# Smaller first loads, matrices made on chip, one tanh for the first coefficients, and the V and G work moved through the level loop of a decoder layer

## The diff under test

1. The load of the mixing rows is replaced by a load `first` with mixing tiles 0 and 1, the small columns and a column `follows`; the second load keeps the own rows, A and mixing tile 2. The identity is made on GpSimd, and the predecessor matrix `prev` on ScalarE from the identity and `follows`; xx is now (1 - miu_x) x + miu_x x_last.
2. One junk product fewer. The projection for W is five products of 32 columns, one for each residue, which land side by side, and one tanh takes them all.
3. The decay's input is the added sum x5 instead of two accumulated products. Mixing tile 2 is normalised, transposed and projected later.
4. `kq0`, a copy of kq, is gone; the diagonal product `ruk` and its sums come right behind level 0. The coefficients and mixes of G and V go behind levels 1 to 3, the G and V products later in the loop, the second half of V behind the last level, and the last products of G between the two own tiles. ScalarE converts two experts' weights (`high(10, 12)`) behind the copies of y.

Hunks that only rename semaphores, allocate, renumber or lay out the host arrays are left out.

```diff
 PROJECTED = [(0, 1), (1, 3), (3, NS)]
-LN_MIX, LN_OWN, LN_X, LN_F = 0, MT, MT + NK, MT + 2 * NK
...
-EARLY, NEARLY = _offsets((("ident", P), ("shift", NS * SRC), ("A", NS * LR), ("cols", 12), ("own", NK * C)))
+FIRST, NFIRST = _offsets((("mix0", C), ("mix1", C), ("follows", MT), ("cols", 12)))
+EARLY, NEARLY = _offsets((("own", NK * C), ("A", NS * LR), ("mix2", C)))
 BLOCK = (0, 1, 1, 2, 2)
 COPY = (0, 0, 1, 0, 1)
...
             g.memset(neghalf[:], -0.5).then_inc(init_p, 1)
-            g.memset(xT[:, 0:1], 0.0).then_inc(init_p, 1)
+            g.memset(eye[:], 1.0).then_inc(ones_done, 1)
+            pool.wait_ge(ones_done, 1)
+            g.affine_select(eye[:], eye[:], [[-1, P]], ALU.is_equal, 0.0, base=0, channel_multiplier=1).then_inc(ident_done, 1)
             g.memset(hT[:], 0.0).then_inc(init_p, 1)
             def norm_rstd(n, first, tiles):
@@ -325,10 +335,11 @@
                 pool.wait_ge(ln_mv, first + tiles)
                 g.tensor_tensor(rstd[:, t], mv[:, t, 1], neghalf[:, t], ALU.pow).then_inc(ln_rstd, 1)
-            pool.wait_ge(init_p, 3)
-            norm_rstd(0, LN_MIX, 1)
-            norm_rstd(1, LN_MIX + 1, MT - 1)
+            pool.wait_ge(init_p, 2)
+            for k in range(2):
+                norm_rstd(k, LN_MIX[k], 1)
             norm_rstd(2, LN_OWN, NK)
+            norm_rstd(3, LN_MIX[2], 1)
...
@@ -344,7 +355,7 @@
                     kv = even(kq[:, tile(k)], h)
                     pool.wait_ge(lv[k], j + 1)
                     if j == 0:
-                        pool.wait_ge(kq0_done, 1)
+                        pool.wait_ge(ruk_done, 1)
                     if j > 0:
...
-            act.wait_ge(init_p, 3)
+            act.wait_ge(d_first, 16)
+            a.activation(keep[:], col["miu_x"], ACT.Copy, scale=-1.0, bias=1.0).then_inc(keep_done, 1)
+            act.wait_ge(ident_done, 1)
             for k in range(MT):
+                n = len(SLOTS[k]) * ROWS
+                a.activation(prev[:, k, 0:n], ident[:, 0:n], ACT.Copy, scale=EA["follows"][:, k:k + 1]).then_inc(prev_done, 1)
+            act.wait_ge(keep_done, 1)
+            def transposed(k):
                 act.wait_ge(mix_pe, k + 1)
                 n = len(SLOTS[k]) * ROWS
-                a.activation(xmT[:, k, 0:n], bank[k][:, 0:n], ACT.Copy).then_inc(mixT_done, 1)
+                a.activation(xmT[:, k, 0:n], MIX_T[k][:, 0:n], ACT.Copy, scale=keep[:]).then_inc(mixT_done, 1)
             def tanh_of(q, blocks=range(NS)):
                 s0, s1 = PROJECTED[q]
@@ -400,12 +417,16 @@
                 if NS - 1 in blocks:
                     last.then_inc(h_done, 1)
-            tanh_of(0)
+            transposed(0)
+            transposed(1)
+            act.wait_ge(init_p, 2)
+            act.wait_ge(h_pe, 1)
+            a.activation(hT[0:LR, 0, :].rearrange("m (t i) -> m i t", i=NS), bank[HB[0]][0:LR, 0:NS * SRC].rearrange("m (i t) -> m i t", i=NS),
+                         ACT.Tanh).then_inc(h_done, 1)
             tanh_of(1)
-            tanh_of(2, range(2))
             act.wait_ge(w1_pe, 1)
             a.activation(w1[:], bank[3][:, 0:S], ACT.Tanh).then_inc(w1_done, 1)
-            tanh_of(2, range(2, NS))
+            transposed(2)
             act.wait_ge(w2_pe, 1)
             a.activation(dec[:], bank[3][:, S:2 * S], ACT.Exp, bias=col["td_miu"]).then_inc(dec_done, 1)
@@ -413,8 +434,9 @@
             act.wait_ge(init_v, 2)
             for n in range(NH):
                 a.activation(rp[head(n), :, n, :], bank[4][head(n), 0:S].rearrange("p (k t) -> p k t", k=NK), ACT.Copy).then_inc(r_done, 1)
-            act.wait_ge(k_done, 1)
-            a.activation(kq0[:], kq[:], ACT.Copy).then_inc(kq0_done, 1)
+            tanh_of(2)
+            act.wait_ge(ds_pe, 1)
+            a.activation(dsum[:], bank[4][:, 0:NK * NH].rearrange("p (k n) -> p k n", k=NK), ACT.Copy).then_inc(ds_done, 1)
             act.wait_ge(d_post, 16)
             a.activation(wqc[:], W["wq"], ACT.Copy, accum_out=wq_mean[:, 0:1]).then_inc(wq_step, 1)
             act.wait_ge(wq_step, 1)
@@ -438,12 +460,9 @@
             a.activation(g1a[:], bank[7][:, 0:S], ACT.Tanh)
             a.activation(g1b[:], bank[7][:, S:2 * S], ACT.Tanh).then_inc(g1_done, 1)
             high(9, 10)
-            act.wait_ge(ds_pe, 1)
-            a.activation(dsum[:], bank[4][:, 0:NK * NH].rearrange("p (k n) -> p k n", k=NK), ACT.Copy).then_inc(ds_done, 1)
-            high(10, 12)
             act.wait_ge(v_pe, 1)
-            a.activation(vv[:], bank[5][:, 0:S].rearrange("p (k n) -> p k n", k=NK), ACT.Copy).then_inc(v_done, 1)
+            a.activation(vv[:], bank[5][:, S:2 * S].rearrange("p (k n) -> p k n", k=NK), ACT.Copy).then_inc(v_done, 1)
             for k in range(NK):
                 act.wait_ge(lv[k], 6)
@@ -454,14 +473,16 @@
             for k in range(NK):
                 act.wait_ge(lv[k], 7)
             a.activation(flat_at[0:HD, :, HD:P], scores(6)[0:HD], ACT.Copy).then_inc(at_act, 1)
-            act.wait_ge(g_pe, 1)
-            a.activation(gg[:], bank[7][:, 0:S], ACT.Copy).then_inc(g_done, 1)
             act.wait_ge(lv_last, 1)
             a.activation(at2[:], bank[0][:, 0:S].rearrange("p (n t) -> p n t", n=NH), ACT.Copy).then_inc(at_act, 1)
             for k in range(NK):
                 act.wait_ge(y_pe, k + 1)
                 a.activation(y[:, k], bank[Y[k]][:, 0:C], ACT.Copy).then_inc(y_done, 1)
+                if k == 0:
+                    act.wait_ge(g_pe, 1)
+                    a.activation(gg[:], bank[7][:, 0:S], ACT.Copy).then_inc(g_done, 1)
+            high(10, 12)
             for k in range(2):
...
-            mix = lambda t: xmix[:, t, :]
-            dve.wait_ge(d_xmix, 16)
+            mix = lambda k: lambda t: EA[f"mix{k}"]
+            dve.wait_ge(d_first, 16)
             dve.wait_ge(eps_set, 4)
-            row_stats(LN_MIX, mix(0))
-            row_stats(LN_MIX + 1, mix(1))
-            mean_variance(LN_MIX)
-            row_stats(LN_MIX + 2, mix(2))
-            for t in range(1, MT):
-                mean_variance(LN_MIX + t)
-            normed(0, LN_MIX, 1, mix)
+            for k in range(2):
+                row_stats(LN_MIX[k], EA[f"mix{k}"])
+            for k in range(2):
+                mean_variance(LN_MIX[k])
+            normed(0, LN_MIX[0], 1, mix(0))
             dve.wait_ge(d_early, 16)
-            moments(LN_OWN, NK, own)
-            normed(1, LN_MIX + 1, MT - 1, lambda t: mix(1 + t))
+            row_stats(LN_OWN, own(0))
+            normed(1, LN_MIX[1], 1, mix(1))
+            row_stats(LN_OWN + 1, own(1))
+            for t in range(NK):
+                mean_variance(LN_OWN + t)
...
                 per_slot = lambda ap: ap.rearrange("p (s q) -> p s q", s=n)
-                v.scalar_tensor_tensor(per_slot(xx[:, slots[0] * SRC:(slots[-1] + 1) * SRC]), per_slot(bank[3 + k][:, 0:n * SRC]),
+                v.scalar_tensor_tensor(per_slot(xx[:, slots[0] * SRC:(slots[-1] + 1) * SRC]), per_slot(MIX_D[k][:, 0:n * SRC]),
                                        col["miu_x"], per_slot(xmT[:, k, 0:n * ROWS])[:, :, 1:], ALU.mult, ALU.add).then_inc(xx_done, 1)
             mix_input(0)
+            mix_input(1)
+            row_stats(LN_MIX[2], EA["mix2"])
             normed(2, LN_OWN, NK, own)
-            mix_input(1)
-            mix_input(2)
+            mean_variance(LN_MIX[2])
             dve.wait_ge(own_pe, 1)
-            v.tensor_copy(xT[:, 1:], bank[6][:, 0:S]).then_inc(own_done, 1)
+            v.tensor_copy(xT[:], bank[6][:, 1:S + 1]).then_inc(own_done, 1)
             dve.wait_ge(own_done, 1)
-            dve.wait_ge(init_p, 2)
-            v.tensor_tensor(dx[:], xT[:, 0:S], xT[:, 1:], ALU.subtract).then_inc(dx_done, 1)
+            dve.wait_ge(before_done, 1)
+            v.tensor_tensor(dx[:], bank[6][:, 0:S], xT[:], ALU.subtract).then_inc(dx_done, 1)
             dve.wait_ge(dx_done, 1)
@@ -595,31 +619,29 @@
             def add_own(p):
                 dve.wait_ge(mixed_done, MIXED.index(p) + 1)
-                v.tensor_tensor(x5[:, p], mixed[:, p], xT[:, 1:], ALU.add).then_inc(x5_dve, 1)
+                v.tensor_tensor(x5[:, p], mixed[:, p], xT[:], ALU.add).then_inc(x5_dve, 1)
             mix_in(W_)
+            add_own(W_)
+            normed(3, LN_MIX[2], 1, mix(2))
             mix_in(R_)
             mix_in(K_)
+            mix_input(2)
             dve.wait_ge(d_gate, 16)
             by_head = lambda ap: ap.rearrange("p (n i) -> p n i", n=NH)
             v.tensor_reduce(wv_mean[:, 0, :], by_head(W["WvT"]), X, ALU.add).then_inc(wv_step, 1)
             dve.wait_ge(wv_step, 1)
             v.tensor_scalar(wv_mean[:, 1, :], wv_mean[:, 0, :], 1.0 / HD, None, ALU.mult).then_inc(wv_step, 1)
-            dve.wait_ge(wv_step, 2)
-            v.tensor_tensor(by_head(WvTc[:]), by_head(W["WvT"]), bc(wv_mean[:, 1, :], [C, NH, HD]), ALU.subtract).then_inc(wv_step, 1)
             dve.wait_ge(dec_done, 1)
             dve.wait_ge(k_pe, 1)
```

(194 more changed lines are left out.)

6 lines of the change are left out of this document (2 added, 4 removed).

## The computation

```python
def _L0_attn_ref(x, ...):                       # x: normalised, (8, 256, 128)
    x_last = jnp.concatenate([jnp.zeros_like(x[:, :1]), x[:, :-1]], axis=1)
    b_a = x_last - x
    xx = x + b_a * miu_x
    h = jnp.tanh(xx @ A).reshape(5, B * T, 32)
    miu = jnp.einsum('smk,skc->smc', h, Bp).reshape(5, B, T, C) + lam
    x5 = x[None] + b_a[None] * miu
    w_in, k_in, v_in, r_in, g_in = (x5[0], x5[1], x5[2], x5[3], x5[4])
    w = td_miu + jnp.tanh(w_in @ tdA) @ tdB
    k = k_in @ Wk.T * jnp.exp(jnp.minimum(w, 0.0))
    v = v_in @ Wv.T
    r = r_in @ Wr.T
    g = jnp.tanh(g_in @ Wg1) @ Wg2
    y = wkv6(r, k, v, w, u)        # state S <- S*exp(w_t) + k_t v_t; y_t = r_t (S + u k_t v_t)
    yn = ...                       # norm of y over each head, * gamma + beta
    return yn * g @ Wo.T
x = x + _L0_attn_ref(_layernorm(x), ...)
x = x + _L0_xattn_ref(_layernorm(x), ctx, mask, ...)
x = x + _L0_ffn_ref(_layernorm(x), ...)
```

## Where the time went without the edit

| | before |
|---|---|
| median of 3 runs | 65.23 us |
| profiled execution, its own time | 65.1 us |
| its span | 63.3 us |
| TensorE matmul busy | 58.7 us (93%) |
| VectorE busy | 45.2 us (71%) |
| ScalarE busy | 34.9 us (55%) |
| GpSimd busy | 26.5 us (42%) |
| share of TensorE in the chain that ended last | 85% |
| load of the mixing rows | 192.0 KB, 2.7 us from issue to landing |
| second load ("early") | 408.0 KB, 4.9 us from issue to landing |

### Its profile

The page is one execution under the profiler, slowest core; times in us unless marked ns, Lnnn a source line. Parts: engine busy times, 40 slices in busy tenths (PEclk is TensorE's granted clock), DMA queues, the critical chain, the costliest instruction groups (busy, mean ns, idle before and its releaser), DMA issues.

```text
span 63.3 us, 1304 instructions; the slowest of 8 cores (62.2 to 63.3 us)
## 1 busy us (share of the span) xinstructions
PE 58.7 (93%) x393; PEld 48.0 (76%) x393; DVE 45.2 (71%) x173; ACT 34.9 (55%) x106; POOL 26.5 (42%) x54
## 2 busy tenths in 40 slices
PE   4999999999969999999999997999999999999940
PEld 1334798785567978866579947999999999999930
DVE  4363893297999893788665555699999994958960
ACT  5200369998209999416996803298234848574200
POOL 6234400005936777489406670000000999985000
PEclk9999999999999999999999999999999999999999
DMA  0978589999999980000000000000000000000002
GB/s 0 180 109 336 128 149 250 276 279 309 259 288 329 346 307 31 0 0 0 5 0 0 0 0 10 0 0 0 0 0 0 0 0 16 0 0 0 0 0 83
DMA packets 2023, 5.84 MB, mean 92 GB/s; under 512 B 224, under 2 KB 608, under 8 KB 2016
## 3 DMA queue, kind: packets, MB, share of 16 engines
q1 hardware_dynamic: 2016, 5.76, 32.6%
HBM read 5.63 MB, written 0.13 MB: 91 GB/s over the span
## 4 chain that ended last, share of the span: by engine, by line
PE 85%; DVE 7%; issue 2%; POOL 1%; ACT 0%; DVEq 0%
PE ps L1130 13%; PE ps L893 12%; PE ps L962 6%; PE ps L1120 6%; PE ps L1119 6%; PE ps L1118 6%; PE ps L1087 5%; PE ps L1071 3%; PE ps L1079 3%; PE ps L1057 3%; PE ps L926 2%; PE ps L913 2%; PE ps L1045 1%; PE ps L1010 1%; POOL grs L363 1%
## 5 line engine op out<-in xcount | busy, mean ns | idle before, releaser
L356 POOL TENSOR_TENSOR wl<-wffn,wh 128x256 fp32r<-128x256 f32 x15 | 10.6, 742 | 14.0 <-DVE r_tw L818 11.0
L1130 PE MATMUL ps<-wffn,aa 128*128 128x128 f32 x72 | 10.5, 276 | 0.0
L513 ACT ACTIVATE sg<-ps 128x256 f32<-128x256 f32 x16 | 5.9, 384 | 7.1 <-PE ps L1120 7.0
L1118 PE MATMUL ps<-xfh,wh 128*128 128x256 f32 x30 | 9.6, 319 | 0.0
L1130 PEld LDWEIGHTS ps<-wffn,aa 128*128 128x128 f32 x72 | 9.3, 192 | 0.2 <-DVE aa L839 0.2
L893 PE MATMUL ps<-junk 128*128 128x512 bf16 x22 | 8.0, 529 | 0.9 <-DVE junk L547 0.9
L1120 PE MATMUL ps<-xfh,wl 128*128 128x256 f32 x30 | 8.5, 285 | 0.0
L1119 PE MATMUL ps<-xfl,wh 128*128 128x256 f32 x30 | 8.5, 283 | 0.0
L839 DVE TENSOR_TENSOR aa<-sg,ps 128x256 f32<-128x256 f32 (+1 forms) x17 | 6.7, 399 | 1.4 <-PE ps L1130 0.7
L856 DVE SCALAR_TENSOR_TENSOR xtok<-ps,r_tw,xtok 128x128 f32<-128x128 f32 x20 | 6.1, 345 | 0.8 <-PE ps L1130 0.8
L893 PEld LDWEIGHTS ps<-junk 128*128 128x128 bf16 x22 | 2.7, 127 | 4.6 <-issue 3.0
(11 more groups left out here) (194 smaller groups left out, 123.7 us busy)
## 6 DMA issues: line engine op xcount, KB each, us to landing
wffn<-in_wffn SPq DMA_DIRECT2D x6, 576.0 KB, 11.4
early<-in_early SPq DMA_DIRECT2D x1, 408.0 KB, 4.9
proj<-in_proj SPq DMA_DIRECT2D x1, 384.0 KB, 5.4
post<-in_post SPq DMA_DIRECT2D x1, 352.0 KB, 5.6
gproj<-in_gproj SPq DMA_DIRECT2D x1, 280.0 KB, 4.4
ctxT<-in_ctxT SPq DMA_DIRECT2D x1, 256.0 KB, 5.9
xmix<-in_x_mix SPq DMA_DIRECT2D x1, 192.0 KB, 2.7
ints<-in_ints SPq DMA_DIRECT2D x1, 168.0 KB, 2.3
```

Source lines behind the costliest of these rows:

```text
L356: g.tensor_tensor(wl[:, e - WHOLE], wffn[:, e, 0:2 * C], wh[:, e - WHOLE].bitcast(F32), ALU.subtract).then_inc(wl_done, 1)
L513: a.activation(sg[:, e % DEPTH, :], gate, ACT.Silu).then_inc(sg_done, 1)
L1118: t.matmul(dst, hi, xfh[:], start=True, stop=False)
L1130: last = t.matmul(y_at(e, h), aa[:, e % DEPTH, tile(h)], wffn[:, e, 2 * C:3 * C], start=e <= E, stop=e != E)
```

## Expected

Up to the level loop it took TensorE's chain of short products as the bound; behind the loop, ScalarE's in-order copies. 65.23 - 0.5 (start) - 0.1 (loop) + 1.3 (tail) = 65.9, stated as 65.7 us, range 64.5 to 66.4.

## Timing with the edit

The kernel now needs 1.5% more time.

The changed kernel takes 66.32 us (median of 5 runs, 66.05 to 66.44) against 65.23 us: ratio 1.0152, 95% interval 1.0121 to 1.0184. It is 1.09 us slower (1.5%), with the interval clear of 1.

A forecast was written before the change was run, and what follows sets the result against it.

The forecast's parts named there:

- the order of work behind the last level: Behind the level loop: late V and the G products between the own tiles together cost +1.3 us.
- V late: Behind the last level: ScalarE must copy V, then the scores, before the last score product may start; +0.4 us.
- G late: Behind the last level: G products stand between the first and second own tile and delay the second by some 0.9 us.
- The level loop: VectorE keeps its total: diagonal product leaves, one mix enters, additions sit in three levels instead of two; -0.1 us.
- the kq product 0.5 us earlier: Start, up to the kq product (14.38 us before): it comes 0.3 to 0.7 us earlier, say 0.5.
- one junk product fewer: TensorE warm-up: twelve junk matmuls instead of 13 end about 0.44 us sooner; the smaller load brings no more than that.
- the single tanh: ScalarE at the start: first coefficients leave in one tanh instead of five, worth near 1 us there, much given back.
- the first term: The start's -0.5 us, the kq product earlier; called less certain and possibly too small.

## Looking back

### Why the prediction was right in direction and too small

I forecast 65.7 us; it is 66.32 us. The direction holds and the time lies in the stated range, but the loss is 1.09 us and I had said 0.47.

**Main cause: the order of work behind the last level.** Moving the second half of the V product behind the last level, and the last two G products between the two own tiles, lengthens the stretch from the last level to the transpose of x1 from 5.98 to 7.65 us. Those two orders alone, made in the kernel before, cost 1.77 us; with both put back in the changed kernel, it takes what the kernel before takes (62.92 against 62.90 us, mean spans of the cores at full granted clock). I had forecast this mechanism with 1.3 us; it measured 1.67.

- V late: forecast +0.4 us, measured +0.77. I set ScalarE's copies (V 0.38, scores 0.54) against the G products' 1.06 us before, and counted 1.4 us from the level's end to the last score product. It was 1.65 us (22.83 to 24.48 us), since the V products take 0.66 us before their result can be read, not 0.45, and the handovers to ScalarE and back add 0.16 us; the scores' copy starts 0.28 us behind V's. Another 0.16 us I had not counted at all: before, the last score product started that much ahead of the end of the product in front of it (24.21 against 24.37 us), and now, behind a wait, it did not. ScalarE runs its copies in the program's order, so the scores that were ready had to wait for V. The Trainium skill's Perfetto Trace Analysis (Tensor Engine Instruction) says that ScalarE, VectorE and GpSimd are strict first in, first out; the trace agrees: the score copies start at 23.79 us, right behind the V copy, and with V back ahead of the last level the last score product starts 1.08 us after the last level's start instead of 2.32.
- G late: forecast 0.9 us, measured 0.90. TensorE sits idle for 1.0 us waiting for the score copies, and the products that used to fill that wait now delay the second own tile, on which the head norm depends. With G alone put back, the stretch behind the last score product fell from 5.33 to 4.47 us.

**The level loop: forecast -0.1 us, measured -0.53.** With V's second half back ahead of the last level the changed loop takes 8.20 us, against 8.28 before, so the rearranged G and V mixing alone, which I judged as neutral, is worth 0.08 us. The rest is the time of the V products (0.44 us), moved out of the loop into the tail, where it costs more. I had counted its cost there and not its gain here. Taken out of the old loop, V shortens it by only 0.06 us (8.22): there the last level waits for GpSimd, and not for TensorE.

These two errors, the handovers not counted in the tail and the gain not counted in the loop, have nothing to do with each other and cancel: loop and tail together were forecast with +1.2 us and measured +1.14. That this sum came out so near was luck.

**The step that failed: the kq product 0.5 us earlier.** I expected 0.44 us from one junk product fewer and near 1 us from the single tanh, and that the own rows, their difference, the added sum and the third mixing tile would take most of the second back. Nothing was left. In the profiled cores kq starts at 14.41 us against 14.38; over all profiled executions the mean is 13.91 us (32 cores of the four kernels with this start) against 13.87 (16 cores of the two with the old one), a difference of 0.03 +- 0.25 us.

- The smaller load and one junk product fewer bought less than 0.44 us at the first xx (the mix that A's projection reads). In the profiled cores the first xx comes 0.33 us earlier (7.22 against 7.55), over all those cores 0.27 +- 0.24 us (6.70 against 6.97), and over the eight cores of the changed kernel's own execution not at all (7.00 against 6.96).
- The single tanh was no gain of 1 us, since by the trace TensorE had not waited for the five. They took some 1.2 us: the call behind them starts at 9.79 us, the first at 8.61. TensorE came to W's coefficients at 10.17 us, straight from other products; from the junk's end at 6.66 to 14.28 us the chain of the kernel before is TensorE's work alone but for 0.04 us. Here its ScalarE line, and its chain around W's coefficients (L926; ahead of it a projection and the decay's product on the own rows):

```profile
9.79 0.35 ACT L399 ACTIVATE hT<-ps 32x104 f32<-32x104 f32 x1
```

```profile
9.65 0.22 PE ps L914 x2
9.88 0.45 PE ps L930 x2
10.33 0.43 PE ps L926 x2
```

  What did help up to W's mix was the work taken off TensorE ahead of these coefficients: the decay's product (0.45 us) and the third tile's projection (0.44). W's coefficients start at 9.28 us now, but the mix must wait for the own rows' difference, which ends at 10.07 us. So W's mix starts 2.89 us after the first xx instead of 3.32, a gain of 0.43 us. No run has the single tanh alone.
- Then the coefficients of R and K start 1.80 us after W's mix, in the kernel before 1.08. With the third tile's two products moved away, the interval was 1.53 us and the stretch from the first xx to kq 6.86 us, as before the change (6.83 to 7.02 over the cores), instead of 7.19. With the added sum undone instead, it was 7.10: there TensorE has four products in a row, one of them in the sum's place. From the decay's product to k's, TensorE has no gap, so the inserted tile costs its time, 0.3 us.

Together: my terms were -0.5, -0.1 and +1.3, and I shaded their 65.9 to 65.7 in mistrust of the first term. They measured 0.0, -0.5 and +1.7, which makes 1.14 us in the trace and 1.09 in the time. The shading went the wrong way: the uncertain gain was too large, not too small.

### What to carry to other kernels

Before a product is moved out of a tight loop, ask who reads it next and what stands behind that reader on an engine that works in order: V late gained 0.44 us in the loop and cost 1.24 us behind it, through ScalarE's copies. Before a faster operation is given a price, ask who waited for it: here nobody had waited for the five tanh. A product that fills another engine's wait is free where it is, and costs its full time one product later. An earlier start is worth only what is left at the first mark that everything passes, here the kq product: read the gain there, over all cores, and not at the load.

### What the runs showed that I had not expected

- TensorE's rate in the warm-up changes at another time on each core. The junk products, 512 columns each, start 0.43 us apart, which is the 1.2 GHz level; in the changed kernel's core 2 they come 0.22 us apart (2.4 GHz) from 4.73 us on, in core 0 they keep 0.43 us to the end, so that the first mixing products start at 5.39 in the one and 6.07 us in the other. The granted clock stands at 1.00 in all these stretches, so that column does not show it. The difference is larger than the 0.44 us of a junk product, so what one of them is worth can't be read from one core. The timeline of weight loads in cores 0 and 2 (start, us, engine, line, operation):

```profile
4.37 0.15 PEld L916 LDWEIGHTS ps<-junk 128*128 128x128 bf16 x1 [0.28 <-issue]
4.79 0.15 PEld L916 LDWEIGHTS ps<-junk 128*128 128x128 bf16 x1 [0.28 <-issue]
```

```profile
4.37 0.15 PEld L916 LDWEIGHTS ps<-junk 128*128 128x128 bf16 x1 [0.28 <-issue]
4.73 0.32 PEld L916 LDWEIGHTS ps<-junk 128*128 128x128 bf16 x2 [0.21 <-issue]
```

  The Trainium skill's TensorE: Matmul & The Clock Gate (Part 1) says that products start N / 1.2 GHz apart while the array is cold and about half of that once it is warm, and that the change comes at varying times; the trace agrees with both (0.43 and 0.22 us for 512 columns, and two cores that differ).
- The kq product's start varies by up to 1.1 us from core to core (13.26 to 14.38 us in the kernel before), most of it there already at the first xx (6.40 to 7.55 us); from the kq product to the transpose of x1 the cores of one run agree within 0.03 us.
